# A two-layer graph network: the last stretch of visits and of the final update planned anew

## The chip, the cores and the metric

One core of one Trainium2 chip runs the whole program. The metric is the device time of one launch in microseconds (us). PE is the tensor engine, DVE the vector engine, ACT the scalar engine, POOL is GpSimd and SP the engine that issues most of the transfers.

## What is computed

6250 nodes with 128 features, 200000 edges sorted by target node. Layer 0 is a message network over the edges with an update of the nodes, whose result x1 is a normalised 6250 x 128 array. Layer 1 averages x1 over the incoming edges, runs a two-layer network on it, and normalises again:

```python
x = _layernorm(x + _L0_gnn_ref(x, edge_attr_128, edge_index, ...))   # x1
msgs = x[src]
agg = segment_sum(msgs, dst)                    # layer 1: sum of x1 over incoming edges
agg = agg / maximum(deg, 1)
h = relu(concat([x, agg]) @ W1 + b1)
h = relu(h @ W2 + b2)
out = _layernorm(x + h)
```

## The kernel before

**Steps.** The edges lie in 56 groups of 7 steps, 512 edges a step; QUADS = 392 steps in all. Every engine runs the same loop over steps s, in order, and waits on semaphores; PE may be a step or two ahead of DVE. After step 392 the loop goes on to ENDQ = 480 for what is left of layer 1.

**Counts.** While layer 0 is computed, each group g also makes a matrix A_d[g] (source nodes by 128 target columns, bf16): how often each source node sends to each target of the group. It is stored to memory. The source nodes are NB = 49 blocks of 128.

**Visits.** Layer 1's sum is a matrix product: for each group d and each block of source nodes, x1 of the block (two halves, hence two matmuls a block) times A_d[d]. A *visit* (s, d, lo, hi) does the blocks lo..hi of group d in step s. PE's `visit` (line 1159 is its matmul) sums them in a PSUM tile of 120 columns, DVE's `add_visit` (line 935) adds the tile to `sumT` at a column that is read from memory into a register. An add of step s is made in DVE's step s + 1, ahead of the parts of the update. There are two PSUM banks; the visits of consecutive steps with visits take turns, and a visit waits until the adds of the step two visiting steps ago are made. 56 x 49 = 2744 blocks have to be visited. A block of source nodes can be visited once its x1 is there: x1 comes in 13 *units* of up to 4 blocks (`UNITS`, each a chain over the steps s0 to s0 + 9); the last unit (blocks 46 to 48) begins at step 392. `plan_visits` places the visits greedily: at most VB = 14 blocks a step, two visits a step before step 392 and one after, in the order of d once all blocks are ready.

**Slots and loads.** Each visit's piece of A_d is loaded by SP (line 753) into a slot of 14 blocks: a ring of RA = 4 slots up to step 396, then of RT = 12. `plan_loads` puts the load of a visit LEAD = 4 steps ahead (AHEAD = 10 late in the kernel), but not ahead of the visit that had the slot last, and keeps the loads in order.

**The last update.** The nodes are updated in 13 parts w of 4 blocks. Each has seven pieces of work k: PE k=0 (lines 1218, 1220: first matmul, needs xT_l from memory and the mean, which POOL makes at line 853 when the last visit to the part's columns is added), ACT k=1 (line 1367, relu), PE k=2 (line 1228), DVE k=3 (lines 1022 to 1035), ACT k=4 (line 1374, sqrt), DVE k=5 (lines 1041, 1042), ACT k=6 (line 1381, scale and shift; then the store of the result, line 1384, and the loads for part w + 3, lines 1353 and 1354, since there are three buffers). `plan_last` places k=0 of part w two steps after the last visit that touches it and piece k in step LAST_AT[w] + k.

In the plan before, 300 visits (2094 blocks) lie in steps below 392 and 77 (650 blocks) in 392 to 468. Of these, steps 405 to 452 hold 48 visits of 346 blocks, most of 3 to 9 blocks, and steps 453 to 468 hold the four last groups (52 to 55), 14 blocks a visit. LAST_AT is 407, 412, 417, 421, 426, 430, 435, 439, 444, 449, 453, 470, 471.

Of the kernel before, what the change touches and what calls it, by code (L numbers as in the profile page):

```python
# [19 lines left out]
ALU = mybir.AluOpType  # L20
# [4 lines left out]
P = 128  # L25
# [17 lines left out]
GW = 120  # L43
# [62 lines left out]


def plan_last():
# [8 lines left out]
LAST_AT = plan_last()  # L117
L_LEN = 8
ENDQ = LAST_AT[-1] + L_LEN + 1
UNIT_AT = {s0 + k: (u, k) for u, (lo, hi, s0) in enumerate(UNITS) for k in range(-4, U_LEN + 1)}  # L120
VISITS_AT = {s: [i for i, v in enumerate(VISITS) if v[0] == s] for s, d, lo, hi in VISITS}
LAST_VISIT = [max(i for i, (s, d, b0, b1) in enumerate(VISITS) if 112 * d - SLACK < P * hi) for lo, hi in LAST_UNITS]


def plan_slots():

    slots, used, before, rounds, late = [], {}, [], [], 0
    for i, (s, d, lo, hi) in enumerate(VISITS):
        r = i % RA
        if s >= QUADS + LEAD:  # L130
            r, late = late % RT, late + 1
        slots.append(r)
        before.append(used[r][-1] if r in used else None)
        used.setdefault(r, []).append(i)
        rounds.append(len(used[r]))
    return slots, before, rounds


SLOT, BEFORE, ROUND = plan_slots()


def plan_loads():

    at, last = {}, 0
    for i, (s, d, lo, hi) in enumerate(VISITS):
        last = max(last, s - (AHEAD if s >= QUADS + AHEAD + LEAD else LEAD),
                   -1 if BEFORE[i] is None else VISITS[BEFORE[i]][0])
        at.setdefault(last, []).append(i)
    return at
# [449 lines left out]
def build_edges(nc, ctx, sem, sb, v):  # L599
# [100 lines left out]

    def last_at(s, k):

        return LAST_AT.index(s - k) if s - k in LAST_AT else None

    def last_columns(w):
# [3 lines left out]
    def sync(sp):  # L709
# [31 lines left out]

        def load_visit(i):

            s, d, lo, hi = VISITS[i]
            r = SLOT[i]
# [6 lines left out]
            sp.wait_ge(c_out[d % 2], 16 * len(PARTS) * (d // 2 + 1))  # L752
            sp.dma_start(A_v[r][:, 0:(hi - lo) * P], v["A_d"][d][:, lo * P:hi * P]).then_inc(a_in[r], 16)

# [43 lines left out]
        def fast():  # L798
            load_q(0)
            load_ids(1)  # L800
            v["table_stored"](sp)
            for s in range(ENDQ):
                g, q = divmod(s, GQ)
                load_chunk_of(s)
                if q == 1 and 1 <= g < GROUPS - 1:
                    sp.wait_ge(sum_mm, g * GQ)
                    load_ids(g + 1)
                if 1 <= q <= len(PARTS) and 1 <= g <= GROUPS:
                    store(g - 1, q - 1)
                unit_loads(s)  # L810
                unit_degrees(s)
                for i in LOADS_AT.get(s, ()):
                    load_visit(i)
# [43 lines left out]
    def vector(dve):  # L857
# [154 lines left out]

        def last_step(s):

            w = last_at(s, 3)
            if w is not None:
                n, k = last_columns(w)[1], w % 2
# [4 lines left out]
                V.tensor_tensor(z, ps_y[k][:, 0:n * D].rearrange("p (j n) -> p j n", n=D),  # L1022
                                b2bc[:].unsqueeze(1).broadcast_to([P, n, D]), ALU.add).then_inc(l_z, 1)
# [10 lines left out]
                for j in range(n):  # L1034
                    last = V.bn_aggr(mv_l[k][:, j, :], st_l[:, j, :])
                last.then_inc(l_var, 1)
            w = last_at(s, 5)
            if w is not None:
                n, k = last_columns(w)[1], w % 2
                dve.wait_ge(l_sd, w + 1)  # L1040
                l_link(V.reciprocal(rs_l[k][:, 0:n], sd_l[k][:, 0:n]))
                V.scalar_tensor_tensor(shift_l[k][:, 0:n], mv_l[k][:, 0:n, 0], -1.0, rs_l[k][:, 0:n], ALU.mult,
                                       ALU.mult).then_inc(l_rs, 1)

        def fast():
# [6 lines left out]
            for s in range(ENDQ):  # L1052
# [16 lines left out]
                if g + 1 < GROUPS and q == 5:  # L1069
                    clear(g + 1)  # L1070
                last_step(s)

        fork(dve, flag, fast, gen["vector"], force_general)

    def tensor(pe):
# [127 lines left out]

        def last_step(s):

            w = last_at(s, 0)
            if w is not None:
                cols, n = last_columns(w)
                k = w % 2
                o = ps_h[k][:, 0:n * P]  # L1210
                if w == 0:
# [8 lines left out]
                T.matmul(o, w1[:, 1, :], sumT[:, cols], start=False, stop=True).then_inc(l_hidden, 1)  # L1220
            w = last_at(s, 2)
            if w is not None:
                n, k = last_columns(w)[1], w % 2
                pe.wait_ge(l_relu, w + 1)
                if w >= 2:
                    pe.wait_ge(l_z, 2 * (w - 2) + 1)
                for j in range(n):
                    last = T.matmul(ps_y[k][:, j * D:(j + 1) * D], hT_l[k][:, j * P:(j + 1) * P], w2[:], start=True, stop=True)
                last.then_inc(l_y, 1)

        def fast():
# [4 lines left out]
            for s in range(ENDQ):  # L1236
# [5 lines left out]
                for i in VISITS_AT.get(s, ()):  # L1242
                    visit(i)
                last_step(s)
                if s < NQ:
# [6 lines left out]
    def scalar(act):  # L1252
# [103 lines left out]

        def last_step(s):

            w = last_at(s, 1)
            if w is not None:  # L1360
                n, k = last_columns(w)[1], w % 2
# [5 lines left out]
                A.activation(hT_l[k][:, 0:n * P], ps_h[k][:, 0:n * P], ACT.Relu, bias=b1_sb[:, 0:1]).then_inc(l_relu, 1)  # L1367
            w = last_at(s, 4)
            if w is not None:
                n, k = last_columns(w)[1], w % 2  # L1370
                act.wait_ge(l_var, w + 1)
                if w >= 2:
                    act.wait_ge(l_rs, w - 1)
                A.activation(sd_l[k][:, 0:n], mv_l[k][:, 0:n, 1], ACT.Sqrt, bias=eps_col[:, 0:1]).then_inc(l_sd, 1)
            w = last_at(s, 6)
            if w is not None:
                n, k = last_columns(w)[1], w % 2
                z = z_l[w % 3].rearrange("p (j n) -> p j n", n=D)
                act.wait_ge(l_rs, w + 1)
                for j in range(n):  # L1380
                    last = A.activation(z[:, j, :], z[:, j, :], ACT.Identity, scale=rs_l[k][:, j:j + 1], bias=shift_l[k][:, j:j + 1])
                last.then_inc(l_norm, 1)
# [6 lines left out]
        def fast():  # L1389
# [5 lines left out]
            for s in range(ENDQ):  # L1395
# [13 lines left out]
                last_step(s)  # L1409

# [613 lines left out]
```

## Time and profile before

| | |
|---|---|
| median of 3 runs | 3086.9 us (3080.61 to 3097.86) |
| the profiled execution's own time | 3084.44 us |
| its span (first to last instruction) | 3082.6 us |
| mean granted clock of PE | 0.800 |
| PE busy | 2285.7 us, 74% |
| DVE busy | 1666.7 us, 54% |

The busy shares are averages over the whole kernel. Times in timelines are counted from the span's start. For the last stretch the time at which each engine reaches a step can be told from the number of its matmuls: two a block.

### The profile page before, as it was taken

How to read it: one execution, taken by the hardware profiler on the slowest of the kernel's cores; microseconds unless marked ns; L12 is line 12 of the kernel's file. 1: busy time of each engine (PE TensorE's matmuls, PEld its weight loads, DVE VectorE, ACT ScalarE, POOL GpSimd, SP SyncE). 2: the span in 40 equal slices, each digit the busy share in tenths (PEclk: the TensorE clock that was granted, in tenths of full speed). 3: DMA queues.
4: the chain of work that ended last, by engine and by line, in shares of the span. 5: the costliest groups of instructions: out<-in, count | busy, mean ns of one | idle time of the engine just before them, and what ended most of it. 6: DMA issues, size and time to landing. Idle time of an engine off the chain costs nothing.

```text
span 3082.6 us, 59597 instructions
## 1 busy us (share of the span) xinstructions
PE 2285.7 (74%) x19638; PEld 1932.5 (63%) x19638; DVE 1666.7 (54%) x5573; ACT 1428.8 (46%) x3734; POOL 1505.2 (49%) x1605
## 2 busy tenths in 40 slices
PE   6776866867777766877777777777786777778876
PEld 6665655656666665666566666666575656667765
DVE  5554655655545644555555555545564554555544
ACT  2554644544544544544544544544353454355422
POOL 4555465555545554555554555444545454444201
PEclk8876777877777787787788778888887788879899
DMA  6444454554445554455555555555564556565675
GB/s 222 123 135 136 136 148 135 148 151 140 143 144 149 155 155 117 145 174 165 159 161 150 148 172 159 162 163 159 148 189 131 162 170 179 156 171 171 182 240 179
DMA packets 301457, 487.79 MB, mean 158 GB/s; under 512 B 120155, under 2 KB 171997, under 8 KB 301145
## 3 DMA queue, kind: packets, MB, share of 16 engines
q1 hardware_dynamic: 234862, 368.52, 39.1%
q0 software_dynamic: 50016, 102.53, 13.0%
q10 hardware_dynamic: 16266, 12.88, 1.3%
q8 instruction: 159, 2.61, 0.3%
q14 instruction: 154, 1.25, 0.1%
HBM read 375.62 MB, written 108.13 MB: 157 GB/s over the span
## 4 chain that ended last, share of the span: by engine, by line
PE 46%; issue 23%; another core or an unknown queue 14%; DVE 10%; ACT 5%; DVEq 1%; POOL 1%; ACTq 0%; POOLq 0%
PE ps_pre L1106 12%; PE ps_cnt L1123 11%; PE ps_sum L1143 8%; PE ps_l L1159 7%; DVE edgeK L905 4%; PE ps_pre L1109 3%; DVE edgeL L903 2%; ACT counts L1262 2%; DVE pre L918 1%; PE ps_sum L1145 1%; ACT farN L1282 1%; DVE nodeE L895 1%; PE ps_u L1183 1%; ACT h L1302 1%
## 5 line engine op out<-in xcount | busy, mean ns | idle before, releaser
L846 POOL DMA_INDIRECT gath<-P_d,src_i x1535 | 1455.0, 948 | 1390.2 <-DVE pre L918 502.9
L1106 PE MATMUL ps_pre<-wc,eT_c 128*128 128x128 f32 x3128 | 705.6, 342 | 124.0 <-issue 120.1
L918 DVE TENSOR_TENSOR pre<-ps_pre,gath 128x512 f32<-128x512 f32 x384 | 263.1, 685 | 972.1 <-remote 704.9
L1106 PEld LDWEIGHTS ps_pre<-wc,eT_c 128*128 128x128 f32 x3128 | 568.2, 223 | 174.3 <-issue 145.7
L1123 PE MATMUL ps_cnt<-edgeK,edgeL 128*128 128x250 bf16 (+1 forms) x3128 | 553.7, 329 | 165.8 <-ACT counts L1262 91.6
L905 DVE TENSOR_SCALAR edgeK<-iotaK,key 128x500 bf16<-128x500 f16 (+1 forms) x1564 | 667.2, 487 | 0.0
L1262 ACT ACTIVATE counts<-ps_cnt 128x1000 bf16<-128x1000 f32 x391 | 405.4, 1037 | 376.3 <-remote 281.1
L1143 PE MATMUL ps_sum<-edgeN,h 128*128 128x40 f32 x3128 | 473.6, 298 | 105.9 <-issue 102.5
L1143 PEld LDWEIGHTS ps_sum<-edgeN,h 128*128 128x128 f32 x3128 | 444.3, 214 | 129.9 <-issue 117.5
L1123 PEld LDWEIGHTS ps_cnt<-edgeK,edgeL 128*128 128x128 bf16 x3128 | 311.2, 109 | 280.5 <-issue 185.4
L1292 ACT ACTIVATE edgeN<-farN 128x160 f32<-128x160 f32 x391 | 128.1, 328 | 683.1 <-remote 596.4
L1109 PE MATMUL ps_pre<-Qw,nodeE 120*128 120x128 bf16 x1564 | 374.4, 239 | 68.2 <-issue 67.1
L1159 PE MATMUL ps_l<-A_v,x1h 128*128 128x120 bf16 x4692 | 336.8, 228 | 118.7 <-issue 109.5
L1159 PEld LDWEIGHTS ps_l<-A_v,x1h 128*128 128x128 f16 x4692 | 290.8, 104 | 155.2 <-issue 150.9
L1282 ACT ACTIVATE farN<-iotaN,rel_g 128x40 f32<-128x40 f16 x1564 | 378.2, 313 | 2.4 <-issue 2.2
L1302 ACT ACTIVATE h<-pre 128x512 f32<-128x512 f32 x391 | 243.8, 624 | 266.2 <-DVE pre L918 196.4
L903 DVE TENSOR_SCALAR edgeL<-iotaL,low 128x132 bf16<-128x132 f16 x1564 | 328.0, 270 | 0.0
L935 DVE TENSOR_TENSOR sumT<-ps_l,sumT 128x120 f32 x377 | 104.7, 278 | 264.5 <-remote 154.9
L1109 PEld LDWEIGHTS ps_pre<-Qw,nodeE 120*128 120x128 bf16 x1564 | 174.6, 112 | 75.1 <-issue 75.0
L1145 PE MATMUL ps_sum<-edgeB,onesb 128*128 128x40 bf16 x1564 | 117.3, 187 | 68.0 <-issue 68.0
L1145 PEld LDWEIGHTS ps_sum<-edgeB,onesb 128*128 128x128 bf16 x1564 | 117.1, 126 | 66.9 <-issue 66.9
L895 DVE TENSOR_SCALAR nodeE<-rel_c,pidq 120x512 bf16<-120x512 bf16 x391 | 135.3, 346 | 0.0
(156 smaller groups left out, 1481.4 us busy)
## 6 DMA issues: line engine op xcount, KB each, us to landing
eT_c<-eT SPq DMA_DIRECT2D x196, 512.0 KB
A_d<-counts SPq DMA_DIRECT2D x168, 384.0 KB
rel_c<-rel_d SPq DMA_DIRECT2D x196, 240.0 KB
A_v<-A_d SPq DMA_DIRECT2D x74, 448.0 KB
gath<-P_d,src_i POOLq DMA_INDIRECT x1535
A_v<-A_d SPq DMA_DIRECT2D x187, 128.0 KB
A_d<-counts SPq DMA_DIRECT2D x56, 416.0 KB
Qw<-Q_d SPq DMA_DIRECT2D x56, 180.0 KB
```

Source lines behind the costliest of these rows:

```text
L846: pool.indirect_dma_start(gath[:, q, t * D:(t + 1) * D], None, v["P_d"], bass.IndirectOffsetOnAxis(ap=src_i[g % 2][:, c:c + 1], axis=0)).t ...
L903: V.tensor_scalar(edgeL[x][:, j, :], iotaL[:, :, 0:LC], low[k][:, q * QT + j:q * QT + j + 1], None, ALU.is_equal)
L905: last = V.tensor_scalar(edgeK[x][:, ROFF[j]:ROFF[j] + A2 * w], iotaK[j][:, :, 0:A2 * w // KR], key[k][:, q * QT + j:q * QT + j + 1], None ...
L918: V.tensor_tensor(pre[s % 2][:], ps_pre[s % 2][:], gath[:, q, :], ALU.add).then_inc(pre_add, 1)
L1106: T.matmul(o, eT_c[c % RE][:, e0:e0 + P], wc[:], start=True, stop=False)
L1109: last = T.matmul(o, nodeE[x][:, t * P:(t + 1) * P], Qw[g % 2][:, q, :], start=False, stop=True)
L1123: last = T.matmul(o[:, :, w0:w0 + w], edgeL[x][:, j, 0:P], r, start=(j == 0), stop=(j == QT - 1 and q == 0), skip_group_check=True)
L1143: T.matmul(ps_sum[:, cols], h[x][:, t, :], edgeN[x][:, t, :], start=False, stop=True, skip_group_check=True)
L1159: last = T.matmul(l1_part(i), x1h[:, a, part, :], A[:, (a - lo) * P:(a - lo) * P + GW], start=(a == lo and part == 0), stop=(a == hi - 1 a ...
L1262: A.activation(counts[k][:].rearrange("p (b a) d -> p b a d", b=2)[:, :, :, bass.ds(off, W0)], ps_cnt[:, :, 0:AB * W0].rearrange("p b (a d ...
L1282: last = A.activation(farN[:, j, :], iotaN[:, q, :, 0:WN // KR], ACT.Square, scale=-1.0, bias=rel_g[k][:, q * QT + j:q * QT + j + 1])
L1302: A.activation(h[x][:, :, 0:D], pre[x][:].rearrange("p (t n) -> p t n", n=D), ACT.Silu).then_inc(silu, 1)
```

## The change

The plan is changed, and the code that follows it; the arithmetic is the same.

- `plan_visits`: up to four visits a step from step 392 on (still 14 blocks together), in one PSUM bank and one slot. When all blocks are ready, the first visit with more than 9 blocks is still preferred (so the last groups' 14-block visits come first), then the order of d. A group may be visited as soon as its columns of `sumT` have been cleared (s0 + 1) and not only when the unit is done (s0 + 9).
- `plan_slots`, `plan_loads`, `load_visits`: a slot for each step instead of each visit, several pieces in it; neighbouring groups with the same blocks come in one transfer.
- `plan_last`: the length of a step is estimated (0.1 us a block, 0.3 us a visit, at least 1.5 us up to step 401 and 0.7 us after), and piece k of part w is placed at a time, parts 4 us apart, pieces at L_STEPS.

By the new rules there are 339 visits (2206 blocks) below step 392 and 93 (538 blocks) in steps 392 to 430: 15 visits of 182 blocks in 392 to 404 (from 393 on the big ones of groups 52 to 55, one a step) and 78 visits of 356 blocks in 405 to 430. ENDQ becomes 472. Step of k=0 for the 13 parts: 409, 412, 415, 418, 421, 424, 426, 429, 433, 439, 444, 450, 456. k=6: 417, 420, 423, 426, 429, 432, 437, 443, 449, 454, 460, 466, 471. On ACT, k=1 of part w + 2 comes ahead of k=6 of part w. The slot ring gives step 395 and step 396 the same slot 0.

```diff
@@ plan_visits
         ready = max([hi for lo, hi, s0 in units if s0 + U_LEN <= s], default=0)
+        zeroed = max([hi for lo, hi, s0 in units if s0 + 1 <= s], default=0)
         left = VB
-        for _ in range(2 if s < QUADS else 1):
+        for _ in range(2 if s < QUADS else 4):
...
-                if s < (d + 1) * GQ + GQ + 2 or ready < NB and 112 * d + SLACK + GW > P * ready:
+                if s < (d + 1) * GQ + GQ + 2 or zeroed < NB and 112 * d + SLACK + GW > P * zeroed:
...
-                if n >= (4 if s < QUADS - 2 * GQ else 1) and (best is None or n > best[0] and ready < NB):
+                if n >= (4 if s < QUADS - 2 * GQ else 1) and (best is None or n > best[0] and (ready < NB or n > 9)):
@@ plan_last
-    at = []
-    for lo, hi in LAST_UNITS:
-        s = max(s for s, d, b0, b1 in VISITS if 112 * d - SLACK < P * hi) + 2
-        at.append(max(s, at[-1] + 1 if at else 0))
-    return at
+    start, now = {}, 0
+    for s in range(QUADS, QUADS + 20 * GQ):
+        start[s] = now
+        blocks = sum(VISITS[i][3] - VISITS[i][2] for i in VISITS_AT.get(s, ()))
+        now += max(0.1 * blocks, 0.3 * len(VISITS_AT.get(s, ())), 1.5 if s <= QUADS + U_LEN else 0.7)
+    steps, first = [], 0
+    for w in range(len(LAST_UNITS)):
+        first = max(first, start[VISITS[LAST_VISIT[w]][0] + 1] + 2)
+        steps += [(next(s for s in start if start[s] >= first + t), first + t, w, k) for k, t in enumerate(L_STEPS)]
+        first += 4
+    return sorted(steps, key=lambda step: step[1])
...
+L_STEPS = (0, 2, 3, 5, 9, 10, 11)
@@ plan_slots
-    for i, (s, d, lo, hi) in enumerate(VISITS):
-        r = i % RA
+    for b, s in enumerate(sorted(VISITS_AT)):
+        r = b % RA
         if s >= QUADS + LEAD:
             r, late = late % RT, late + 1
@@ plan_loads
-    for i, (s, d, lo, hi) in enumerate(VISITS):
-        last = max(last, s - (AHEAD if s >= QUADS + AHEAD + LEAD else LEAD),
-                   -1 if BEFORE[i] is None else VISITS[BEFORE[i]][0])
+    for s in sorted(VISITS_AT):
+        last = max(last, s - (AHEAD if s >= QUADS + AHEAD + LEAD else LEAD), -1 if BEFORE[s] is None else BEFORE[s])
@@ sync
-            if BEFORE[i] is not None:
-                sp.wait_ge(l1_mm, BEFORE[i] + 1)
+            if BEFORE[s] is not None:
+                sp.wait_ge(l1_mm, VISITS_AT[BEFORE[s]][-1] + 1)
...
-            sp.dma_start(A_v[r][:, 0:(hi - lo) * P], v["A_d"][d][:, lo * P:hi * P]).then_inc(a_in[r], 16)
+            for d, m, lo, hi, at in PIECES[s]:
+                for g in range(max(d, d + m - 2), d + m):
+                    sp.wait_ge(c_out[g % 2], 16 * len(PARTS) * (g // 2 + 1))
+                sp.dma_start(A_v[r][:, at * P:(at + m * (hi - lo)) * P].rearrange("p (d n) -> p d n", d=m),
+                             v["A_d"][d:d + m, :, lo * P:hi * P].rearrange("d p n -> p d n")).then_inc(a_in[r], 16)
@@ tensor, visit
-            A = A_v[SLOT[i]]
-            pe.wait_ge(a_in[SLOT[i]], 16 * ROUND[i])
+            A = A_v[SLOT[s]][:, OFFSET[i] * P:(OFFSET[i] + hi - lo) * P]
+            pe.wait_ge(a_in[SLOT[s]], LANDED[s])
@@ every engine's loop
-                last_step(s)
+                for w, k in LAST_AT.get(s, ()):
+                    last_step(w, k)
```

## Rows read from the trace of the kernel before

**Rows 1.** The page, busy time and share of the span of each engine.

```profile
PE 2285.7 (74%) x19638; PEld 1932.5 (63%) x19638; DVE 1666.7 (54%) x5573; ACT 1428.8 (46%) x3734; POOL 1505.2 (49%) x1605
```

**Rows 2.** Windows: stretch, us, busy PE, PEld, DVE, ACT, POOL, PEclk, DMA share, GB/s.

```profile
2958.40:3049.20 90.80, 74.06 (x896) 59.12 (x896) 47.00 (x179) 26.38 (x62) 12.70 (x10) 0.98 0.84 266
...
3063.90:3082.60 18.70, 3.35 (x17) 2.09 (x16) 4.12 (x18) 3.64 (x9) 1.68 (x2) 0.72 0.07 21
```

**Rows 3.** Waits from 2924 us on: total, times, longest.

```profile
PE ps_l L1159 <- DVE sumT L935: 18.0, 12, 2.9
```

**Rows 4.** Timeline of DVE around one part of the update (start, us, what).

```profile
2972.65 0.69 DVE L1022 TENSOR_TENSOR eT_c<-ps_cnt,l_b 128x512 f32<-128x512 f32 x1 [0.56 <-PE ps_cnt L1228]
...
2975.82 0.28 DVE L935 TENSOR_TENSOR sumT<-ps_l,sumT 128x120 f32 x1 [0.43 <-issue]
2976.64 0.28 DVE L935 TENSOR_TENSOR sumT<-ps_l,sumT 128x120 f32 x1 [0.54 <-DVE sumT L935]
2976.84 0.17 DVE L1041 RECIPROCAL rs_l<-sd_l 128x4 f32<-128x4 f32 x1
...
2977.86 0.28 DVE L935 TENSOR_TENSOR sumT<-ps_l,sumT 128x120 f32 x1 [0.39 <-issue]
```

**Rows 5.** Timeline of DVE, two adds of one step in the main stage.

```profile
2852.65 0.27 DVE L935 TENSOR_TENSOR sumT<-ps_l,sumT 128x120 f32 x1
2853.13 0.28 DVE L935 TENSOR_TENSOR sumT<-ps_l,sumT 128x120 f32 x1 [0.21 <-DVE sumT L935]
```

**Rows 6.** Timeline of PE: the last unit's start, visits, and one part.

```profile
2926.16 0.91 PE L1173 MATMUL ps_u<-sumT,wagg 128*128 128x384 f32 x2
...
2937.16 3.31 PE L1159 MATMUL ps_l<-A_v,x1h 128*128 128x120 bf16 x60
...
2977.19 1.08 PE L1218 MATMUL ps_pre<-gath,l_w 128*128 128x512 f32 x2
...
2978.97 2.05 PE L1159 MATMUL ps_l<-counts,x1h 128*128 128x120 bf16 x36
2980.86 1.11 PE L1228 MATMUL ps_cnt<-l_w,pre 128*128 128x128 f32 x8
```

**Rows 7.** Timeline of ACT and its queue: relu, scale and shift, load for part w + 3.

```profile
2979.17 0.69 ACT L1367 ACTIVATE pre<-ps_pre,l_b 128x512 f32<-128x512 f32 x1 [3.45 <-PE ps_pre L1220]
2979.75 1.64 ACT L1381 ACTIVATE eT_c<-eT_c,shift_l,rs_l 128x128 f32<-128x128 f32 x4
...
3011.84 1.64 ACT L1381 ACTIVATE eT_c<-eT_c,shift_l,rs_l 128x128 f32<-128x128 f32 x4
...
3013.99 0.50 ACTq L1353 DMA_DIRECT2D gath<-x1T_d  x1
```

**Rows 8.** DMA issues in 2965 to 2995 and 2995 to 3040 us: KB each, us to landing.

```profile
gath<-x1T_d ACTq DMA_DIRECT2D x3, 256.0 KB, 4.1
...
counts<-A_d SPq DMA_DIRECT2D x6, 448.0 KB, 5.3
```

**Rows 9.** Timeline: the last add of DVE and the last store.

```profile
3063.61 0.28 DVE L935 TENSOR_TENSOR sumT<-ps_l,sumT 128x120 f32 x1 [0.54 <-PE ps_l L1159]
...
3075.11 0.35 ACTq L1384 DMA_DIRECT2D out<-eT_c  x1
```

**Rows 10.** PE at the lower clock: timeline row and window after an idle of 2.17 us.

```profile
2994.51 1.92 PE L1220 MATMUL ps_pre<-sumT,l_w 128*128 128x512 f32 x2
...
2994.00:2998.00 4.00, 4.00 (x28) 2.27 (x27) 0.57 (x2) 1.54 (x4) 0.00 (x0) 0.63 0.25 74
```

**Rows 11.** Windows of line 1302 (once a step, and its table loads), three stretches.

```profile
653.70:791.90 138.20, 13.15 (x21) 0.76 0.49 143
1153.90:1256.60 102.70, 8.74 (x14) 0.68 0.45 130
2671.70:2892.40 220.70, 22.54 (x32) 0.84 0.61 176
```

**Rows 12.** Line 1159 from 400 to 2924 us: why PE was idle before it.

```profile
  issue: 249.0, 305
```

More of the change, by code:

```diff
@@ L105 @@
 LAST_UNITS = [(lo, min(lo + UB, NB)) for lo in range(0, NB, UB)]
+VISITS_AT = {s: [i for i, v in enumerate(VISITS) if v[0] == s] for s, d, lo, hi in VISITS}
+UNIT_AT = {s0 + k: (u, k) for u, (lo, hi, s0) in enumerate(UNITS) for k in range(-4, U_LEN + 1)}
+LAST_VISIT = [max(i for i, (s, d, b0, b1) in enumerate(VISITS) if 112 * d - SLACK < P * hi) for lo, hi in LAST_UNITS]
+L_STEPS = (0, 2, 3, 5, 9, 10, 11)
 def plan_last():
-    at = []
-    for lo, hi in LAST_UNITS:
-        s = max(s for s, d, b0, b1 in VISITS if 112 * d - SLACK < P * hi) + 2
-        at.append(max(s, at[-1] + 1 if at else 0))
@@ L125, in plan_slots @@
+    steps, first = [], 0
[4 more added lines that the diff above has]
+    return sorted(steps, key=lambda step: step[1])
+LAST_STEPS = plan_last()
+LAST_AT = {s: [(w, k) for at, _, w, k in LAST_STEPS if at == s] for s, _, _, _ in LAST_STEPS}
+ENDQ = LAST_STEPS[-1][0] + 1
 def plan_slots():
-    slots, used, before, rounds, late = [], {}, [], [], 0
@@ L128, in plan_slots @@
-    for i, (s, d, lo, hi) in enumerate(VISITS):
-        r = i % RA
+    slot, before, offset, pieces, landed, used, late = {}, {}, {}, {}, {}, {}, 0
+    count = [0] * RT
+    for b, s in enumerate(sorted(VISITS_AT)):
+        r = b % RA
         if s >= QUADS + LEAD:
             r, late = late % RT, late + 1
[L132 to L136, printed above, removed]
@@ L139 @@
-SLOT, BEFORE, ROUND = plan_slots()
+        slot[s], before[s], used[r] = r, used.get(r), s
+        at, parts = 0, []
+        for i in VISITS_AT[s]:
+            _, d, lo, hi = VISITS[i]
+            offset[i] = at
+            if parts and parts[-1][2:4] == [lo, hi] and parts[-1][0] + parts[-1][1] == d:
+                parts[-1][1] += 1
+            else:
+                parts.append([d, 1, lo, hi, at])
+            at += hi - lo
+        pieces[s] = parts
+        count[r] += len(parts)
+        landed[s] = 16 * count[r]
@@ L142, in plan_loads @@
+    return slot, before, offset, pieces, landed
+SLOT, BEFORE, OFFSET, PIECES, LANDED = plan_slots()
 def plan_loads():
     at, last = {}, 0
-    for i, (s, d, lo, hi) in enumerate(VISITS):
-        last = max(last, s - (AHEAD if s >= QUADS + AHEAD + LEAD else LEAD),
-                   -1 if BEFORE[i] is None else VISITS[BEFORE[i]][0])
-        at.setdefault(last, []).append(i)
+    for s in sorted(VISITS_AT):
+        last = max(last, s - (AHEAD if s >= QUADS + AHEAD + LEAD else LEAD), -1 if BEFORE[s] is None else BEFORE[s])
+        at.setdefault(last, []).append(s)
@@ L811, in fast @@
                 unit_degrees(s)
-                for i in LOADS_AT.get(s, ()):
-                    load_visit(i)
+                for visited in LOADS_AT.get(s, ()):
+                    load_visits(visited)
                 if s == GQ:
@@ L1011, in l_link, with last_step @@
             dve.wait_ge(l_dv, l_parts[0])
[L1013 to L1017, printed above, removed]
+        def last_step(w, k):
+            if k == 3:
+                n, x = last_columns(w)[1], w % 2
                 z = z_l[w % 3].rearrange("p (j n) -> p j n", n=D)[:, 0:n, :]
@@ L1034, in last_step @@
                 for j in range(n):
-                    last = V.bn_aggr(mv_l[k][:, j, :], st_l[:, j, :])
+                    last = V.bn_aggr(mv_l[x][:, j, :], st_l[:, j, :])
                 last.then_inc(l_var, 1)
-            w = last_at(s, 5)
-            if w is not None:
-                n, k = last_columns(w)[1], w % 2
+            if k == 5:
+                n, x = last_columns(w)[1], w % 2
                 dve.wait_ge(l_sd, w + 1)
-                l_link(V.reciprocal(rs_l[k][:, 0:n], sd_l[k][:, 0:n]))
-                V.scalar_tensor_tensor(shift_l[k][:, 0:n], mv_l[k][:, 0:n, 0], -1.0, rs_l[k][:, 0:n], ALU.mult,
+                l_link(V.reciprocal(rs_l[x][:, 0:n], sd_l[x][:, 0:n]))
+                V.scalar_tensor_tensor(shift_l[x][:, 0:n], mv_l[x][:, 0:n, 0], -1.0, rs_l[x][:, 0:n], ALU.mult,
                                        ALU.mult).then_inc(l_rs, 1)
@@ L1202, in unit_step, with last_step @@
                 last.then_inc(u_tr, 1)
-        def last_step(s):
-            w = last_at(s, 0)
-            if w is not None:
+        def last_step(w, k):
+            if k == 0:
                 cols, n = last_columns(w)
-                k = w % 2
-                o = ps_h[k][:, 0:n * P]
+                x = w % 2
+                o = ps_h[x][:, 0:n * P]
                 if w == 0:
@@ L1220, in last_step @@
                 T.matmul(o, w1[:, 1, :], sumT[:, cols], start=False, stop=True).then_inc(l_hidden, 1)
-            w = last_at(s, 2)
-            if w is not None:
-                n, k = last_columns(w)[1], w % 2
+            if k == 2:
+                n, x = last_columns(w)[1], w % 2
                 pe.wait_ge(l_relu, w + 1)
@@ L1227, in last_step @@
                 for j in range(n):
-                    last = T.matmul(ps_y[k][:, j * D:(j + 1) * D], hT_l[k][:, j * P:(j + 1) * P], w2[:], start=True, stop=True)
+                    last = T.matmul(ps_y[x][:, j * D:(j + 1) * D], hT_l[x][:, j * P:(j + 1) * P], w2[:], start=True, stop=True)
                 last.then_inc(l_y, 1)
@@ L1243, in fast @@
                     visit(i)
-                last_step(s)
+                for w, k in LAST_AT.get(s, ()):
+                    last_step(w, k)
                 if s < NQ:
@@ L1355, in load_last, with last_step @@
                           v["x1_d"][cols, :].rearrange("(j p) n -> p j n", p=P)).then_inc(l_x_in[r], 16)
[L1357 to L1361, printed above, removed]
+        def last_step(w, k):
+            if k == 1:
+                n, x = last_columns(w)[1], w % 2
                 act.wait_ge(l_hidden, w + 1)
@@ L1366, in last_step @@
                     act.wait_ge(l_y, w - 1)
[L1367 to L1370, printed above, removed]
+                A.activation(hT_l[x][:, 0:n * P], ps_h[x][:, 0:n * P], ACT.Relu, bias=b1_sb[:, 0:1]).then_inc(l_relu, 1)
+            if k == 4:
+                n, x = last_columns(w)[1], w % 2
                 act.wait_ge(l_var, w + 1)
@@ L1373, in last_step @@
                     act.wait_ge(l_rs, w - 1)
[L1374 to L1377, printed above, removed]
+                A.activation(sd_l[x][:, 0:n], mv_l[x][:, 0:n, 1], ACT.Sqrt, bias=eps_col[:, 0:1]).then_inc(l_sd, 1)
+            if k == 6:
+                n, x = last_columns(w)[1], w % 2
                 z = z_l[w % 3].rearrange("p (j n) -> p j n", n=D)
@@ L1380, in last_step @@
                 for j in range(n):
-                    last = A.activation(z[:, j, :], z[:, j, :], ACT.Identity, scale=rs_l[k][:, j:j + 1], bias=shift_l[k][:, j:j + 1])
+                    last = A.activation(z[:, j, :], z[:, j, :], ACT.Identity, scale=rs_l[x][:, j:j + 1], bias=shift_l[x][:, j:j + 1])
                 last.then_inc(l_norm, 1)
@@ L1408, in fast @@
                         load_last(w)
-                last_step(s)
+                for w, k in LAST_AT.get(s, ()):
+                    last_step(w, k)
         fork(act, flag, fast, gen["scalar"], force_general)
```

16 lines of the change are left out of this document (3 added, 13 removed).

## The prediction

> **What bounds the kernel now.** I read the busy shares first [rows 1]: PE is the busiest engine at 74%, no engine is full, so the answer lies in single stages. The change touches two: the steps after 391, which it rebuilds, and the steps before, into which it moves 112 blocks of visits (2206 against 2094). I then read the windows of the last stretch [rows 2]. From the first piece of the update to the end of the small visits (2958.4 to 3049.2 us) PE is busy 74.06 of 90.8 us and DVE 47.00; from the last add to the end (18.7 us) all is latency. The waits [rows 3] say who holds PE in between: DVE's add, 18.0 us in 12 waits. The timeline of DVE shows why [rows 4]. Two adds in a row start 0.82 us apart (2975.82, 2976.64), though each is busy 0.28: 0.54 us pass in which DVE does nothing. The add's column comes out of a register that is read anew for each add. And a part's k=3 with what follows takes 3.17 us until the next add can start (2972.65 to 2975.82). So in the small visits it is DVE's sequence, not its busy time, that counts.
>
> **Prices.** All from [rows 4, 6, 7, 8]. An add: 0.82 us start to start. A part's k=3: 3.17 us to the next add's start; of that 0.62 (0.82 less the 0.20 at which another operation follows an add) is already in the add's 0.82, so 2.55. Its k=5: 1.02 (2976.84 to 2977.86) less 0.62, 0.40. On PE 36 matmuls take 1.89 us (2978.97 to 2980.86), so a block (two) costs 0.105 and a step of 14 blocks 1.47 us; k=0 costs 1.78 (2977.19 to 2978.97), k=2 about 0.94 by 8 of the same fp32 matmuls. On ACT k=6 takes 2.15 us from its start to the load that it issues (3011.84 to 3013.99), and relu to k=6 0.58. The load of 256 KB lands after 4.1 us, one of 448 KB after 5.3.
>
> **Steps below 392: 112 blocks more.** Line 1302 runs once a step. Without visits a step takes 138.2 / 21 = 6.58 us in one stretch and 102.7 / 14 = 7.34 in another; in groups 51 to 54 (332 blocks, 11.9 a step; 28 steps, the other 4 of the 32 are table loads) 220.7 / 28 = 7.88 [rows 11]. The difference, 0.54 to 1.30 us for 11.9 blocks, is 0.05 to 0.11 us a block; the upper value is PE's price. Times 112: 5 to 12 us; hidden wholly, 0. PE's idle time before visits there is issue only, 249.0 us [rows 12], so a visit seldom waits for its slot and the deeper ring gives nothing back. I take 7. The table of clearing costs nothing: it only lets visits be placed earlier. The merged loads save SP some issues in these steps; nothing there waits for a visit's load, so 0.
>
> **Steps 392 to 404.** The unit's chain (2926.16 to about 2944) was covered by 10-block visits; now by 14-block ones, 4 x 0.105 = 0.4 us more in each. Before, visit 395 starts at 2937.16 [rows 6]; four steps of 0.4 more, minus the wait for the unit that they fill, put it about 1 us later, and with 1.47 for its blocks it ends at 2939.8. Now comes a new wait: steps 395 and 396 have slot 0 both, so SP issues 396's load, and behind it in its queue those of 397 to 399, only then. 448 KB take 5.3 us: 2945.1. The three behind stream in faster than PE eats them or nearly so. Nine steps of 1.47 to the end of 404, and the unit's transposes, 0.4: 2958.7. Step 405's visits end at 2960.2, where DVE starts on their adds. If the slot's wait were free this would be some 5 us earlier.
>
> **Steps 405 to 430, the core.** 78 visits of 356 blocks in 26 steps (before, steps 405 to 452 had 48 visits with 346 blocks). The planner prices a visit at 0.3 us and a step of 14 blocks at 1.4. PE needs 356 x 0.105 = 37.4, and with eight k=0 and six k=2, 14.2 + 5.6, 57 us. DVE needs 78 x 0.82 = 64.0, seven k=3 x 2.55 = 17.9 and five k=5 x 0.40 = 2.0: 83.9 us. Since a visit waits for the adds of two steps earlier, PE falls in with DVE. I add 4 us for places where DVE does wait: k=0 of part w + 3 stands on PE a step or so after k=6 of part w that issues its load, and the visits of the next step are queued behind that k=0. From k=5 of w: 2.15 + 4.1 + 1.78 + 1.47 = 9.5 us to the end of the next visits, while DVE has three steps of adds, 7.4 us, and 2.95 of pieces: 10.3, just enough; for parts 6 and 7, placed tighter (426, 429), it is not, 2 us each. The last add ends at 2960.2 + 83.9 + 4 = 3048. That is 15.6 us before that of the kernel before, 3063.6 [rows 9].
>
> **After the last add.** Before, only parts 11 and 12 were left, 11.5 us to the last store's issue, and 7.5 from there to the end of the span (3075.11 to 3082.6) [rows 9]. Now k=5 of part 5 is in DVE's step 431, so k=6 of parts 5 to 12 is still to come, and it runs in a loop: k=6 of w issues the load for w + 3; k=0 of w + 3 waits for it; k=1 of w + 3 stands on ACT ahead of k=6 of w + 1, which issues the next load. Once round: 2.15 + 4.1 + 1.98 (k=0 to relu) + 0.58 = 8.8 us a part [rows 6 to 8]; before, the part's load was issued ahead of the relu two parts on, and no such loop closed. k=6 of part 5 starts at 3048 + 0.6; parts 6 to 9 follow at 8.8: 3083.8. Its load for part 12 starts 2.15 later, lands after 4.1 and brings k=0 and relu of the small part (0.9), then k=6 of part 10: 3091.0; two more k=6 with the pieces between, 6 us: last store's issue at 3097.0. Plus 7.5: 3104.5. In that loop PE is busy about 2.8 of 8.8 us. Where it had idled, the profile shows 0.63 of full clock and 1.92 us for a pair of matmuls that takes about 1.02 at full clock [rows 10], and the stretch after the last add is granted 0.72 [rows 2]. At the lower level (1.2 GHz) a round is 1.5 us longer; over five rounds up to 7.5, of which I take 4.
>
> **Sum.** Span 3104.5 + 4 + 7 = 3115.5 against 3082.6. The profiled run's own time is 1.8 above its span, so 3117.3, and that run (3084.44) is 2.5 under the median 3086.9, within the spread of the runs. I predict 3117 us, 1% slower.
>
> **The add's price, the disputed term.** [rows 5] show two adds of one step 0.48 apart in the main stage, where DVE came from a long queue of other work: the register may be read while earlier work runs. In the last stretch nothing lies ahead, and 0.82 is what pairs in it show, also in steps with two visits. I take 0.82; 0.48 is the lower bound. The rule of the Trainium skill that speaks to this is in "VectorE: DVE Perf Modes", section The DRAIN you can't avoid: a semaphore between two Vector instructions costs nothing beyond the flush. By it the second add would follow the first in about its busy time, and this change would cost DVE 22 us for the 78 adds instead of 64 and the time would be that of rival (a) below or a few us less; the 0.54 us idle in this trace disagree, unless the register read accounts for all of it.
>
> **Rivals.** (a) *Adds are cheap, PE bounds steps 405 to 430.* At 0.48 DVE needs 37.4 + 19.9 = 57 us, as PE does, and the last add is at 3021. The loop of the loads still holds: k=6 of part 0 cannot start before about 2986 (2960.2, 17.6 for twelve steps of visits, 5.5 for pieces of PE, 3 for k=3), nine rounds of 8.8 to part 9 give 3065, 13.2 and 7.5 more 3086, with 7, 4 and 1.8 about 3099. For it: [rows 5]. Against: [rows 4]. (b) *Faster.* One transfer for two visits and a ring that now looks four steps ahead instead of two calm the transfers below step 392. It decides for faster above (3117 - 3071) / 46 groups = 1 us a group, of some 54; at 1.25 it gives 3060. Against it, [rows 12]: PE never waits for a slot there. (c) *Worse.* PE's full price for the 112 blocks, landings of 6 us instead of 4.1 in the loop (5 rounds, 10 us), the full loss of clock: 3117 + 5 + 10 + 3.5 = 3136. (d) *The part's loop does not bind*, because loads land in 3 us and the clock stays: 3117 - 5.5 - 4 = 3108, inside the forecast's own range.
>
> **Chances and range.** The forecast with its own range 3102 to 3132, (d) included: 0.63. (a), 3085 to 3102: 0.17. (b): 0.10. (c), above 3134: 0.10. Half a percent, about what a measurement of this kernel can tell from no change, is 15.4 us: 3071.5 to 3102.3 is the same. So faster 0.10, same 0.17, slower 0.73. The range 3092 to 3134 leaves out (b), (c) and the lower part of (a).
>
> **What would show it.** In the trace after: adds of a step 0.82 apart, and DVE with hardly any wait for PE between the adds of step 405 and 430, PE waiting for DVE's add more than 18 us; a wait of PE for a load of A_d at step 396 of about 5 us; the last add near 3055; after it, relu to relu of neighbouring parts 9 to 10 us apart, each after a wait of PE for the load from x1T_d. It is wrong if the adds stand 0.5 apart or less, if parts follow each other at 5 us after the last visit, or if a step below 392 got shorter.

## The result, and the profile after

| | before | after |
|---|---|---|
| median of 24 runs each | 3088.45 us (3070.47 to 3113.83) | 3105.95 us (3087.42 to 3128.68) |
| span of the profiled run | 3082.6 us | 3110.6 us |

The ratio is 1.0057 with a 95% interval of 1.0034 to 1.0079: 17.6 us slower, 10 to 24. Single runs of one kernel scatter by 11 us (standard deviation), which is more than most effects here. So below, the *last stretch*, from the last unit's first matmul to the end of the span, is read from each kernel's one profile (the three kernels that share the changed kernel's last stretch gave 187.1, 187.7 and 187.9 us; the three that share the plan before, with their own slots, 156.4, 158.1 and 159.1), and what is left of the timed difference is the *steps below 392*.

The windows of the changed kernel (columns as in [rows 2]): from the unit's start to the adds of step 405, from there to the last add, from there to the end.

```profile
2923.50:2960.20 36.70, 29.78 (x402) 26.29 (x403) 9.93 (x42) 4.73 (x9) 0.00 (x0) 0.91 0.69 211
2960.20:3050.00 89.80, 66.08 (x805) 54.64 (x802) 41.19 (x159) 15.53 (x34) 13.92 (x11) 0.94 0.57 184
3050.00:3110.60 60.60, 24.21 (x54) 12.42 (x54) 17.37 (x70) 16.65 (x41) 1.67 (x2) 0.55 0.25 70
```

The third row is the loss: 60.6 us after the last add, against 18.7 in [rows 2], with PE granted 0.55 of its clock. The last add comes 126.5 us after the unit's start (before: 3063.9 - 2926.2 = 137.7), the end 187.1 us after it (before 156.4).

DVE's timeline in the middle of steps 405 to 430, which answers to [rows 4]:

```profile
2982.29 0.69 DVE L1042 SCALAR_TENSOR_TENSOR eT_c<-eT_c,gath 128x512 f32<-128x512 f32 x1
...
2984.74 0.28 DVE L952 TENSOR_TENSOR sumT<-ps_l,sumT 128x120 f32 x1 [0.43 <-issue]
2985.56 0.28 DVE L952 TENSOR_TENSOR sumT<-ps_l,sumT 128x120 f32 x1 [0.54 <-DVE sumT L952]
2986.38 0.28 DVE L952 TENSOR_TENSOR sumT<-ps_l,sumT 128x120 f32 x1 [0.54 <-DVE sumT L952]
2987.21 0.28 DVE L952 TENSOR_TENSOR sumT<-ps_l,sumT 128x120 f32 x1 [0.54 <-PE ps_l L1175]
2988.03 0.28 DVE L952 TENSOR_TENSOR sumT<-ps_l,sumT 128x120 f32 x1 [0.54 <-PE ps_l L1175]
2988.85 0.28 DVE L952 TENSOR_TENSOR sumT<-ps_l,sumT 128x120 f32 x1 [0.54 <-DVE sumT L952]
2989.68 0.28 DVE L952 TENSOR_TENSOR sumT<-ps_l,sumT 128x120 f32 x1 [0.54 <-PE ps_l L1175]
```

These are the seven adds of three steps (413 to 415), 0.82 us from start to start whether the view names PE or DVE itself as the releaser: neither is what takes the time. The seven ask 5.7 us of DVE; their 42 blocks ask 4.4 of PE.

PE after the last add (its timeline), and ACT's queue beside it:

```profile
3056.80 2.05 PE L1233 MATMUL ps_pre<-gath,l_w 128*128 128x512 f32 x2 [7.08 <-DMA gath<-x1T_d]
...
3066.63 2.04 PE L1233 MATMUL ps_pre<-gath,l_w 128*128 128x512 f32 x2 [3.22 <-DMA gath<-x1T_d]
3068.46 1.91 PE L1235 MATMUL ps_pre<-sumT,l_w 128*128 128x512 f32 x2
...
3076.64 2.04 PE L1233 MATMUL ps_pre<-gath,l_w 128*128 128x512 f32 x2 [3.41 <-DMA gath<-x1T_d]
```

```profile
3070.41 0.69 ACT L1381 ACTIVATE pre<-ps_pre,l_b 128x512 f32<-128x512 f32 x1 [5.73 <-PE ps_pre L1235]
3071.00 1.64 ACT L1393 ACTIVATE eT_c<-eT_c,shift_l,rs_l 128x128 f32<-128x128 f32 x4
3072.66 0.39 ACTq L1396 DMA_DIRECT2D out<-eT_c  x1
3073.14 0.46 ACTq L1368 DMA_DIRECT2D gath<-x1T_d  x1
...
3080.43 0.69 ACT L1381 ACTIVATE pre<-ps_pre,l_b 128x512 f32<-128x512 f32 x1 [5.91 <-PE ps_pre L1235]
```

Read them as one ring: relu of a part (3070.41), then the older part's scale and shift, its store, the load (3073.14), PE's wait of 3.41 us for it, k=0 (3076.64), the next relu (3080.43). One round takes 10.0 us. PE's clock in the round (columns as in [rows 2]):

```profile
3070.00:3080.00 10.00, 5.81 (x13) 2.95 (x12) 2.86 (x12) 2.52 (x6) 0.00 (x0) 0.50 0.28 79
```

PE's waits from 2924 us on, which answer to [rows 3]:

```profile
PE ps_pre L1233 <- DMA gath<-x1T_d: 28.5, 9, 7.1
...
PE ps_l L1175 <- DVE sumT L952: 11.2, 7, 3.7
```

Of the 28.5 us, 20.2 lie after the last add.

### The profile page after: what moved, and what is told of

It is laid out like the page before. It is cut to its first block, busy times and chain, and to the rows that moved or that the text cites. A ratio compares the mean times of both kernels' runs of the same rounds, so it can differ in the third digit from the quotient of the medians.

```text
span 3110.6 us, 59783 instructions
## 1 busy us (share of the span) xinstructions
PE 2325.7 (75%) x19638; PEld 1970.4 (63%) x19638; DVE 1680.1 (54%) x5628; ACT 1429.3 (46%) x3734; POOL 1500.6 (48%) x1605
## 4 chain that ended last, share of the span: by engine, by line
PE 50%; issue 17%; another core or an unknown queue 13%; DVE 9%; ACT 7%; DMA 2%; DVEq 1%; ACTq 1%; SPq 0%; POOL 0%; POOLq 0%
PE ps_pre L1122 12%; PE ps_cnt L1139 11%; PE ps_l L1175 9%; PE ps_sum L1159 8%; DVE edgeK L922 3%; PE ps_pre L1125 3%; ACT counts L1277 2%; DVE edgeL L920 2%; ACT farN L1297 1%; PE ps_sum L1161 1%; ACT h L1317 1%; DMA gath<-x1T_d 1%; DVE pre L935 1%; PE ps_u L1199 1%
## 5 line engine op out<-in xcount | busy, mean ns | idle before, releaser
L1122 PE MATMUL ps_pre<-wc,eT_c 128*128 128x128 f32 x3128 | 713.2, 346 | 113.7 <-issue 111.0
L1122 PEld LDWEIGHTS ps_pre<-wc,eT_c 128*128 128x128 f32 x3128 | 577.7, 227 | 160.1 <-issue 129.4
L1139 PE MATMUL ps_cnt<-edgeK,edgeL 128*128 128x250 bf16 (+1 forms) x3128 | 561.7, 332 | 154.6 <-ACT counts L1277 79.7
L1159 PE MATMUL ps_sum<-edgeN,h 128*128 128x40 f32 x3128 | 484.3, 301 | 148.1 <-issue 144.1
L1159 PEld LDWEIGHTS ps_sum<-edgeN,h 128*128 128x128 f32 x3128 | 459.0, 218 | 173.3 <-issue 156.9
L1175 PE MATMUL ps_l<-A_v,x1h 128*128 128x120 bf16 x4856 | 354.8, 230 | 120.9 <-issue 109.1
L1175 PEld LDWEIGHTS ps_l<-A_v,x1h 128*128 128x128 f16 x4856 | 306.5, 105 | 154.5 <-issue 143.8
L952 DVE TENSOR_TENSOR sumT<-ps_l,sumT 128x120 f32 x432 | 120.2, 278 | 313.4 <-remote 169.6
```

The costliest lines, as they stand in the source:

```text
L1122: T.matmul(o, eT_c[c % RE][:, e0:e0 + P], wc[:], start=True, stop=False)
L1139: last = T.matmul(o[:, :, w0:w0 + w], edgeL[x][:, j, 0:P], r, start=(j == 0), stop=(j == QT - 1 and q == 0), skip_group_check=True)
L1159: T.matmul(ps_sum[:, cols], h[x][:, t, :], edgeN[x][:, t, :], start=False, stop=True, skip_group_check=True)
L1175: last = T.matmul(l1_part(i), x1h[:, a, part, :], A[:, (a - lo) * P:(a - lo) * P + GW], start=(a == lo and part == 0), stop=(a == hi - 1 a ...
```

## The experiments

Each kernel was profiled once and timed against the kernel before; the differences in us are the ratio to before, applied to before's median of the same job. The 95% interval of each ratio stands in brackets. "Steps below 392" is the whole less the last stretch, against before.

**1. The load ahead of the relu.** In the changed kernel, `load_last(w + 3)` moves from k=6 to k=4:

```diff
             if k == 4:
...
                 A.activation(sd_l[x][:, 0:n], ..., ACT.Sqrt, bias=eps_col[:, 0:1]).then_inc(l_sd, 1)
+                if w + 3 < len(LAST_UNITS):
+                    load_last(w + 3)
```

> The changed kernel, with the load for part w + 3 issued by ACT behind k=4 of part w instead of behind k=6, so ahead of the relu of part w + 2. Theory (the loop load, k=0, relu, k=6, next load sets the pace after the last add): relu to relu falls from 9.8 us to about 4.5 (ACT's own work a part is 4.1), the stretch from the last add to the end from 60.6 us to 34 to 40, the whole by 20 to 26 us, to about 3083, level with the kernel before. Rival (PE at the lower clock and the chain within a part set the pace): relu to relu stays at 8 or more and the whole changes by less than 6 us.

Median 3087.37, ratio 0.9986 (0.9955 to 1.0017). From the last add to the end 37.7 us, not 60.6; the last stretch 160.4. PE at the same place:

```profile
3056.51 1.16 PE L1242 MATMUL ps_cnt<-l_w,pre 128*128 128x128 f32 x8 [0.78 <-ACT pre L1381]
3057.51 1.02 PE L1233 MATMUL ps_pre<-gath,l_w 128*128 128x512 f32 x2
...
3061.71 1.10 PE L1233 MATMUL ps_pre<-gath,l_w 128*128 128x512 f32 x2 [0.23 <-DMA gath<-x1T_d]
```

Parts follow each other at 3.8 to 4.4 us and the pair of matmuls is back at 1.02 us. The load's issue, moved ahead of one relu and of one part's scale, shift and store, is worth 23 us after the last add and 27 in the last stretch (22 in the timed whole); this alone brings the kernel level with the one before. The ring is shown. From k=0 to relu it is 2.1 us here and was 3.8 in the ring: that part of the gain is PE's clock, which came back once the waits were gone.

**2. Columns that are known.** The adds of visits from step 392 on are made at a constant column, so without the register (the sums then lie at the wrong places; only the time counts):

```diff
-            base = dve.value_load(gbase[0:1, VISITS[i][1]:VISITS[i][1] + 1], min_val=0, max_val=NP_ - 1)
+            base = 112 * VISITS[i][1]
+            if VISITS[i][0] < QUADS:
+                base = dve.value_load(gbase[0:1, VISITS[i][1]:VISITS[i][1] + 1], min_val=0, max_val=NP_ - 1)
```

> The changed kernel, with the adds of steps from 392 on made at the constant column 112 d instead of one read from memory into a register (left out: the exact place of the sums, so the time alone is of interest). Theory (reading the register costs DVE's sequencer 0.5 us before each add): adds of one step start 0.3 to 0.5 us apart instead of 0.82, DVE is no longer ahead of PE, the last add comes 15 to 25 us earlier than 126.5 us after the unit's start, and the end 5 to 18 us earlier, since the loop of the loads stays. Rival (the 0.54 us are the wait for the own semaphore): the adds stay 0.82 apart and nothing moves.

Median 3091.03, ratio 0.9999 (0.9967 to 1.0031). Its DVE timeline:

```profile
2993.61 1.05 DVE L954 TENSOR_TENSOR sumT<-ps_l,sumT 128x120 f32<-128x120 f32 x3
2994.83 1.45 DVE L954 TENSOR_TENSOR sumT<-ps_l,sumT 128x120 f32<-128x120 f32 x4 [0.17 <-PE ps_l L1177]
```

Three adds in 1.05 us, four in 1.45: some 0.36 apart, though each still waits for the one before. So 0.46 of the 0.82 us is the register. The changed kernel's own trace has its parts (ns: least, median, most), on DVE's sequencer, in the view of that one line:

```profile
L949 DVEq TENSOR_LOAD <-gbase x432: 296/304/1565, 401.0 to 3048.9; - x144
L949 DVEq FUSED_REGOPS  x432: 183/183/183, 401.6 to 3049.3; - x144
L949 DVEq SEQ_ASSERT  x432: 23/23/23, 401.9 to 3049.5; - x144
```

The last add came only 7.3 us earlier (119.2 us after the unit's start), less than the 15 expected at least, and the end 7.5 earlier (179.6): PE's waits for the load of x1T_d rose from 28.5 us to

```profile
PE ps_pre L1235 <- DMA gath<-x1T_d: 34.5, 10, 6.6
```

So the ring of the loads takes over as soon as DVE is quick. The planner's 0.3 us a visit was near what an add costs without the register.

**3. The slot of step 396.** In `plan_slots`, `late` starts at 1.

> The changed kernel, with the late slots counted from 1, so that step 396 has slot 1 and not that of step 395. Theory: the wait of 3.54 us at step 396 is gone and step 405 begins 3 to 5 us earlier, the whole is 3 us shorter. Rival (the transfers are short of bandwidth in steps 396 to 406): the waits move to steps 400 to 406 and the whole changes by less than 1.5 us, not measurable.

Median 3095.03, ratio 1.0027 (0.9998 to 1.0057). The timed whole can't tell this from the changed kernel; the trace can. Last stretch 178.8 against 187.1, 8.3 us off, more than the wait of 3.54 us at step 396. First the waits of PE for A_d in the changed kernel's timeline, at steps 396, 404, 405 and 406, then all that are left of them here:

```profile
2940.54 8.76 PE L1175 MATMUL ps_l<-A_v,x1h 128*128 128x120 bf16 x112 [3.54 <-DMA A_v<-A_d]
...
2957.63 1.65 PE L1175 MATMUL ps_l<-counts,x1h 128*128 128x120 bf16 x28 [1.92 <-DMA counts<-A_d]
2959.83 1.65 PE L1175 MATMUL ps_l<-counts,x1h 128*128 128x120 bf16 x28 [0.56 <-DMA counts<-A_d]
2963.59 3.11 PE L1175 MATMUL ps_l<-counts,x1h 128*128 128x120 bf16 x56 [2.11 <-DMA counts<-A_d]
```

```profile
2922.64 1.64 PE L1175 MATMUL ps_l<-counts,x1h 128*128 128x120 bf16 x28 [0.99 <-DMA counts<-A_d]
2925.80 3.11 PE L1175 MATMUL ps_l<-counts,x1h 128*128 128x120 bf16 x56 [1.51 <-DMA counts<-A_d]
```

All of PE's waits for A_d in the last stretch fell from 9.9 us to 2.5. The shared slot held SP's queue (in the changed kernel SP issues nothing from 2926.1 to 2937.0 us), and the unit's chain came later with it: ACT's work on x1 of the unit (line 1345) starts 23.5 us after the unit's start in the changed kernel and 17.9 us after it here, and the loads of A_d that stand behind the unit's stores in SP's queue follow. The rival (the waits move to steps 400 to 406) falls: they shrank.

**4. Earlier visits alone.** The kernel before with `zeroed` in `plan_visits` as in the change, and its own slots.

> The kernel before, with the earlier placing of visits (a group from s0 + 1 of its unit on) and nothing else: 2206 instead of 2094 blocks below step 392, last visit in step 460 instead of 468. Theory of the prediction: the main stage is 7 us longer and the last stretch about 12 shorter, together 5 us faster, near the bound. Rival 1 (PE has idle time enough below step 392): main stage unchanged, 12 us faster. Rival 2 (full price): main stage 12 longer, no change.

Median 3095.18, ratio 1.0031 (1.0004 to 1.0059), 9.6 us slower. The last stretch is 151.7, 4.7 shorter and not 12: the last add comes 132.9 us after the unit's start, only 4.8 earlier than before, so taking 112 blocks off PE there did not save PE's price for them. The steps below 392 are left with +14 us (6 to 23). The full price of PE for 112 blocks is 12.

After these four, the changed kernel and the three variants of it had steps below 392 that were 13, 8, 24 and 14 us *shorter* than before's by this account, where the prediction had 7 longer. The look ahead of loads was the suspect: in the kernel before, 183 of the 300 visits there have their load issued two steps ahead, in the changed kernel all of them four.

**5. New slots alone.** The kernel before with its own visits, but one slot a step (`plan_visits` and the places of the update as before, the rest as in the change).

> The kernel before with its own visits, banks and places of the update, but the changed kernel's slots: one for each step instead of each visit, so that in steps with two visits the loads are issued four steps ahead and not two. Theory formed after the first runs (the deeper look ahead below step 392 gives back what the 112 moved blocks and part of the last stretch cost): stretch from the last unit's start to the end unchanged at 156 us within 3, the whole 15 to 25 us faster than before, near 3068. Rival, as the prediction had it (no visit waits for its slot there, so nothing is given back): within 5 us of before.

Median 3088.19, ratio 0.9998 (0.9973 to 1.0023). Nothing, where 15 to 25 us were expected. That theory falls.

**6. Two steps ahead.** The changed kernel, in `plan_loads`:

```diff
-        last = max(last, s - (AHEAD if s >= QUADS + AHEAD + LEAD else LEAD), -1 if ...)
+        last = max(last, s - (AHEAD if s >= QUADS + AHEAD + LEAD else LEAD if s >= QUADS else 2), -1 if ...)
```

> The changed kernel, with loads of visits below step 392 issued at most two steps ahead in place of four. Theory: if it is the look ahead, the steps below 392 grow by 15 to 25 us and the whole comes to 3120 to 3130. Rival 1 (it is the merged wait, fewer waits of SP and PE for each step, that helps): no change against 3106. Rival 2 (the scatter of runs feigned the difference): no change either, and the kernel before with new slots is not faster.

Median 3081.74, ratio 0.9957 (0.9927 to 0.9987). The opposite of what was expected: 31 us *faster* than the changed kernel (19 to 43, by the two intervals; the two were not timed in one job). SP's waits between 400 and 2890 us, first the changed kernel, then this one; line 769 loads A_d for the visits and waits for their slot, line 749 loads a piece of the edges (`eT_c`) and waits until PE has used the piece before it in the same buffer. The rows of one line add up, whatever releaser the view names:

```profile
SPq L769 <- PE ps_l L1175: 533.7, 94, 21.8
SPq L749 <- PE ps_pre L1125: 430.5, 51, 24.3
SPq L769 <- remote: 365.9, 38, 21.8
SPq L749 <- remote: 330.6, 35, 16.0
```

```profile
SPq L749 <- remote: 826.6, 79, 15.9
SPq L749 <- PE ps_pre L1125: 771.9, 78, 21.3
SPq L769 <- remote: 52.8, 11, 11.0
SPq L769 <- PE ps_l L1175: 22.2, 29, 3.5
```

With four slots and four steps ahead, the slot asked for is in most steps the one that PE is using in this very step. SP waits for it, 900 us in all; two steps ahead, where the slot has long been free, 75 us. But SP does not wait less on the whole: the wait has moved to line 749, and all of its waits in this window sum to 1716 us in the changed kernel and 1742 here. So the 900 us are not a loss in themselves. What can differ is which entry of the queue comes late, and one that is needed came sooner: POOL's wait for the node numbers that SP loads fell from 370.3 us to 329.8. That the 31 us came by this way is argued, not shown.

**7. The same on the kernel before's plan.** Experiment 5 with two steps ahead.

> The kernel before with its own visits and places of the update, slots for each step, and loads of visits below step 392 two steps ahead (a slot was then last used four steps ago, so SP has not to wait for PE). Theory, formed after the run with two steps on the changed kernel (SP's wait for a slot holds up the loads behind it in the same queue; without it the steps below 392 are about 30 us shorter): SP's wait for the slots falls from 890 us to under 100, the last stretch stays at 156 to 158 us, the whole comes to 3055 to 3070. Rival (the gain needs the earlier visits of the changed kernel, or was scatter): 3080 or more.

Median 3043.15, ratio 0.9846 (0.9808 to 0.9885), 47 us faster than before (36 to 59) with the same visits and the same update. SP's wait for slots is 99 us, before's 890, and again the sum of its waits stays (1741 us, before 1729), while POOL's for the node numbers falls from 385.1 us to 330.3:

```profile
SPq L753 <- PE ps_l L1159: 511.8, 123, 15.6
...
SPq L753 <- remote: 378.4, 49, 22.1
```

```profile
SPq L763 <- remote: 68.7, 9, 10.8
...
SPq L763 <- PE ps_l L1169: 29.9, 18, 4.4
```

The kernel before looked only two steps ahead for most of its visits as well, but its four slots held the visits of two steps, so SP waited for them all the same. Experiment 5 differs from this one in the look ahead alone, and had no gain: the gain is that of issuing the loads later into slots for whole steps.

**8. Three steps ahead**, on the changed kernel.

> The changed kernel with loads three steps ahead below step 392 in place of four. The slot was last used four steps ago, so SP hardly waits here either. Theory (it is SP's wait that costs): as with two steps ahead, near 3082, SP's wait for slots under 150 us. Rival (it is the time at which the loads run, nearer to the visit being better): between two and four steps, near 3094, with SP's wait gone all the same.

Median 3072.64, ratio 0.9940 (0.9907 to 0.9974): 36 us faster than the changed kernel (24 to 48), as with two. But SP's wait for slots is 510 us, not under 150, and all of its waits sum to 1770 us, more than the changed kernel's. So the gain goes neither with the wait for slots nor with SP's waits as a whole. It does go with POOL's wait for the node numbers: 322 to 341 us in the four kernels with two or three steps ahead, 349 to 422 in the nine others. The rival of this run (the time at which the loads run) is not ruled out: no run has four steps ahead with slots that are free by then.

**9 and 10. What beats both.** Three amendments of the changed kernel, namely experiments 1 and 3 and visits that are not cut in two:

```diff
                 n = min(ready - done[d], left)
+                if ready == NB and left < VB and n < ready - done[d]:
+                    continue
```

> The changed kernel with three amendments: the load for part w + 3 behind k=4, the late slots counted from 1, and no visit cut in two once all blocks are ready except those of 49 blocks (56 visits instead of 78 from step 405 on). Theory: DVE's adds fall by 22 x 0.82 = 18 us, of which PE's own 57 us let 15 through; from the unit's start to the end 160.4 - 8.3 - 10 to 15, about 138 to 142 us, the whole 45 us under the changed kernel, near 3062. Rival (PE and the loads take over at once): 148 to 152 us, near 3072.

Median 3059.07, ratio 0.9924 (0.9899 to 0.9950). Last stretch 137.3 us, just under the 138 to 142 expected; the whole visits were not tried alone, and by difference (160.4 - 8.3 - 137.3) they bring 15 us; the last add comes 97.9 us after the unit's start. With two steps ahead as well:

> The changed kernel with the three amendments (load behind k=4, late slots from 1, whole visits) and loads two steps ahead below step 392. Theory: the last stretch 137 us and the main stage 30 us shorter than with the three amendments alone, the whole 3025 to 3040. Rival (the two gains overlap or the second was scatter): 3050 to 3065.

Median 3029.11, ratio 0.9804 (0.9774 to 0.9833), last stretch 136.2: the fastest version, 60 us under the kernel before. The two gains add up, as near as the intervals tell.

**11. One visit a step, earlier visits, new slots, load behind k=4.** This is the last stretch of the kernel before, with these amendments.

> The kernel before with one visit a step from step 392 on and its places of the update, but earlier visits, a slot for each step and the load behind k=4. Theory: main stage as the changed kernel's, last stretch 151.7 us as with earlier visits alone or less: the whole 3088.8 - 13 - 5, near 3071. Rival (112 blocks more cost 11 us below step 392 as the kernel with earlier visits alone seemed to say): near 3080.

Median 3075.46, ratio 0.9939 (0.9906 to 0.9971), last stretch 150.7. In the last stretch up to four visits a step (137) beats one (151), once the visits are whole and the ring of the loads is open; the 151 still has the shared slot of step 396, where PE waits 3.7 us for the load, so not all of the 14 us is the visits.

## Why the prediction was right, and where it was not

It said 3117 us, 30 slower; measured were 3106, 17.6 slower. The sign is right, and so are both mechanisms that it named for the last stretch. The number owes something to luck: the last stretch grew by 30.7 us where the sum had 26, and the steps below 392 came out 20 us under what it had for them, so two misses of opposite sign meet. One of its own signs of being wrong did appear: by this account the steps below 392 got shorter. And 3106 is nearest to the number of rival (d), 3108, whose reason the trace refutes: the ring does bind, and the clock does not stay. By its steps:

- *The add at 0.82 us bounds steps 405 to 430.* Right: 78 adds at 0.82. From the first add of step 405 (2961.62) to the end of the last (3049.99) are 88.4 us; the sum said 83.9 + 4. So rival (a), with adds 0.48 apart, falls; the 0.36 of experiment 2 is what an add costs once the register is gone. The sign that was named for it, more than 18 us of PE waiting for DVE, was wrong: it is 11.2. PE also waited 8.3 us for the loads of the parts in these steps, and with those waits taken away by experiment 1 it waits 18.1 us for DVE. The rule of the Trainium skill ("VectorE: DVE Perf Modes", The DRAIN you can't avoid), that a semaphore costs nothing extra, is not refuted: with the semaphore kept and the register gone, 0.46 us of the 0.54 idle vanish.
- *Steps 392 to 404.* The wait at step 396 was 3.54 us, said about 5. Not foreseen were 1.92 + 0.56 us of waits at 404 and 405, and 2.11 at 406. The adds of step 405 began 38.1 us after the unit's start, said 34.0. Experiment 3 puts the slot's whole price at 8.3 us; the step that said "some 5 us" was too small, since it followed only PE and not SP's queue.
- *After the last add: the ring.* Said 56.5 plus 4 for the clock, 60.5; measured 60.6, but by errors that cancel. The load landed after 3.1 us (said 4.1; from its issue to k=0 it took 3.5 in the round shown). PE was at the lower clock (granted 0.50 from 3060 to 3080 us), and k=0 to relu took 3.8 us, 1.8 more than the 1.98 of the sum, where the 4 us for the clock stand for 0.8 a round. Relu to relu 9.5 to 10.0 us, said 9 to 10. Experiment 1 shows that the ring, and not the parts' work, set it.
- *Steps below 392: +7 us.* This is the term that was off, by 20 us and in its sign. The last stretch alone is 30.7 us longer and the whole only 17.6 (10 to 24), so 13 us came back there; the six kernels with these visits below 392, these slots and four steps ahead give 13, 8, 24, 14, 4 and 13 us, 13 on average. Earlier visits with the old slots cost 14 us, more than the 7, and the new slots with the old visits gave 2: the two do not add up to it, each being known to some 9 us only. So rival (b)'s direction was real, with 20 of the 46 us that it needed, but what it gave as the reason (merged transfers and four steps ahead) brought 2 us alone, and which part of the change brings the 13 us stays open.
- What the prediction missed in the same place: it read [rows 12] and concluded that nothing waits for a visit's slot. PE does not; SP does, for 890 us. Experiments 6 to 8 show that 31 to 47 us lay in how many steps ahead the loads are issued, about twice what the whole change moved, though not in SP's time of waiting itself.

## What to carry to other kernels

Before several small operations are packed into one step, price each with its start-to-start distance in the trace, with the register reads of the sequencer, not with its busy time. When an order is written out by hand, follow every buffer once round: a load issued behind an instruction that waits for the previous such load makes a ring whose length is landing time plus all that stands in it. And a load should not be issued as early as its plan allows without a trial of issuing it later: here two or three steps ahead beat four by 31 to 47 us. When a wait in an issuing queue goes, look where it goes to; here it moved to the next load in the queue, and the sum stayed.

## What the runs showed of the hardware

- Reading a column number into a DVE register takes 0.30 us for the load and 0.18 and 0.02 us for what follows (medians in the changed kernel), and adds 0.46 us to an add that is itself busy for 0.28 (0.82 apart with it, 0.36 without, experiment 2).
- In the changed kernel from 3060 to 3090 us PE worked in bursts, with a wait of 3.1 to 3.4 us for each load between them; the granted clock was 0.50 to 0.52, the lower of its two levels (1.2 GHz), and a pair of matmuls took 1.91 us instead of 1.02. In experiment 1, where PE waits at most 1.04 us at a time in the stretch, the granted clock was 1.00 from 3057 to 3067 us and the pair took 1.02.
- 256 KB landed after 3.1 us once the loads of A_d were over (4.1 amid them [rows 8]).
